# A two-way row scan: waits put onto instructions, the upward row added by VectorE, GpSimd held behind VectorE's parts

### What does this kernel compute?

```python
def _L0_conv_ref(fea, W, b):
    Wm = W[:, :, (KH - 1) // 2, 0]          # the middle tap
    def step(carry, x):
        new = relu(einsum('oc,ncw->now', Wm, carry) + b) + x
        return (new, new)
    xs = moveaxis(fea, 2, 0)
    _, ys = scan(step, xs[0], xs[1:])
    down = concatenate([xs[:1], ys])
    _, ys2 = scan(step, down[-1], down[:-1], reverse=True)
    return moveaxis(concatenate([ys2, down[-1:]]), 0, 2)

out = x + _L0_conv_ref(group_norm(x, 32 groups, eps=1e-5), W, b)
```

### Which lines change?

`products` sets its wait for the low part straight ahead of the matmul and takes the count down with a later matmul, on semaphores that alternate by step, in place of a separate decrement. In `add_terms` and `split_high` two waits change places. The upward row is scaled and added to x by one VectorE instruction (`add_row`) in place of ScalarE's `unscale_row` and GpSimd's addition. GpSimd's work on the row of step t waits for `window_open`, which VectorE raises after the last low part (upwards, after `add_row`); the rest of GpSimd's work is put in a new order around it.

```diff
-        plain = sb("plain", [P, 2, K, COLS])
...
-        low_ready = [sem(f"low_ready{g}") for g in range(GROUPS)]
+        low_ready = [[sem(f"low_ready{n}_{g}") for g in range(GROUPS)] for n in range(2)]
...
-        plain_ready = sem("plain_ready")
+        window_open = sem("window_open")
...
@@ -432,15 +431,21 @@
                 pool.tensor_tensor(up_add[:, :], up_far[:, :], up_near[:, :], ALU.add).then_inc(up_step, 1)
                 pool.wait_ge(up_step, 3)
 
+            def centre(t):
+
+                h = row_of(t)
+                pool.tensor_tensor(centred[:, h % 2, :, :], x[:, h, :, :], by_channel(mean), ALU.subtract).then_inc(centred_ready, 1)
+
+            def scale_rstd(j):
+
+                pool.tensor_scalar(rstd_scaled[:, j % 2, :], rstd[:, :], scales[:, j, DOMAIN:DOMAIN + 1], 1.0, ALU.mult, ALU.mult
+                                   ).then_inc(rstd_scaled_ready, 1)
+
             def normalise(t):
 
                 h = row_of(t)
                 j = segment(t)
-                pool.tensor_tensor(centred[:, h % 2, :, :], x[:, h, :, :], by_channel(mean), ALU.subtract).then_inc(centred_ready, 1)
-                if t == 0 or t % 2:
-                    pool.tensor_scalar(rstd_scaled[:, j % 2, :], rstd[:, :], scales[:, j, DOMAIN:DOMAIN + 1], 1.0, ALU.mult, ALU.mult
-                                       ).then_inc(rstd_scaled_ready, 1)
-                    pool.wait_ge(rstd_scaled_ready, j + 1)
+                pool.wait_ge(rstd_scaled_ready, j + 1)
                 pool.wait_ge(centred_ready, h + 1)
                 if t > 1:
                     pool.wait_ge(state_ready, count(t - 1, GROUPS - 1))
@@ -455,34 +460,35 @@
                 pool.tensor_scalar(added[:, t % 2, :, :], rows[:, h, :, :], back, scale_of(t, DOMAIN), ALU.mult, ALU.mult
                                    ).then_inc(added_ready, 1)
 
-            def prepare(t):
-
+            pool.wait_ge(gn_ready, 1)
+            pool.wait_ge(centred_ready, 1)
+            centre(0)
+            scale_rstd(0)
+            normalise(0)
+            place_scales(1)
+            centre(1)
+            scale_rstd(1)
+            row_gains()
+            for t in range(1, STEPS):
+                if t % 2 == 0:
+                    place_scales(segment(t + 1))
+                pool.wait_ge(window_open, t)
                 if t < DOWN:
                     normalise(t)
                 else:
                     rescale(t)
-
-            pool.wait_ge(gn_ready, 1)
-            pool.wait_ge(centred_ready, 1)
-            prepare(0)
-            place_scales(1)
-            row_gains()
-            for t in range(STEPS):
+                if t % 2 == 0 and t + 1 < DOWN:
+                    pool.wait_ge(state_ready, count(t + 1, 0))
+                if t + 1 < DOWN:
+                    centre(t + 1)
+                if t % 2 == 0 and segment(t) < ROWS_SEEN - 1:
+                    keep_norm(segment(t))
+                if t % 2 == 0 and t + 1 < DOWN:
+                    scale_rstd(segment(t + 1))
+                if t == DOWN - 1:
+                    row_bounds()
                 if measured(t):
                     next_bound(segment(t))
-                if t + 1 < STEPS:
-                    if t > 0 and t % 2 == 0:
-                        place_scales(segment(t + 1))
-                    if t > 0 and t % 2 == 0 and segment(t) < ROWS_SEEN - 1:
-                        keep_norm(segment(t))
-                    prepare(t + 1)
-                if t == DOWN - 1:
-                    row_bounds()
-                if t >= DOWN:
-
-                    pool.wait_ge(plain_ready, t - DOWN + 1)
-                    h = row_of(t - 1)
-                    pool.tensor_tensor(x[:, h, :, :], x[:, h, :, :], plain[:, t % 2, :, :], ALU.add).then_inc(out_ready, 1)
 
         @block.scalar
         def _(act):
@@ -546,22 +552,15 @@
 
             def split_high(t, g):
 
+                act.wait_ge(state_ready, count(t, g))
                 if g == 0 and t % 2:
                     act.wait_ge(shift_ready, segment(t))
-                act.wait_ge(state_ready, count(t, g))
                 act.activation(high(t, g), scaled_state(t, g), ACT.Copy, scale=shift(t)).then_inc(high_ready[g], 1)
 
             def root(j):
 
                 act.wait_ge(norm_summed, j)
                 act.activation(roots[:, j % 2:j % 2 + 1], norm_sum, ACT.Sqrt, bias=eps[:, :]).then_inc(root_ready, 1)
-
-            def unscale_row(s):
-
-                act.wait_ge(state_ready, count(s, GROUPS - 1))
-                if s > DOWN + 1:
-                    act.wait_ge(out_ready, s - DOWN - 1)
-                act.activation(plain[:, s % 2, :, :], scaled_row(s), ACT.Copy, scale=scale_of(s - 1, UNDOMAIN)).then_inc(plain_ready, 1)
 
             for t in range(STEPS):
                 if t + 1 < STEPS:
@@ -572,8 +571,6 @@
                     split_high(t + 1, 0)
                 if measured(t):
                     root(segment(t))
-                if t >= DOWN:
-                    unscale_row(t)
                 if t + 1 < STEPS:
                     split_high(t + 1, 1)
                     split_high(t + 1, 2)
@@ -669,7 +666,7 @@
                 dve.wait_ge(high_ready[g], t + 1)
                 factor = FIRST_SCALE if t == 0 else shift(t)
                 dve.scalar_tensor_tensor(out=low(t, g), in0=scaled_state(t, g), scalar=factor, in1=high(t, g), op0=ALU.mult, op1=ALU.subtract
-                                         ).then_inc(low_ready[g], 1)
+                                         ).then_inc(low_ready[t % 2][g], 1)
 
 
             for g in range(GROUPS):
@@ -688,9 +685,9 @@
 
             def add_terms(t, g):
 
+                dve.wait_ge(acc_ready, count(t, g))
                 if g == 0:
                     dve.wait_ge(added_ready, t + 1)
-                dve.wait_ge(acc_ready, count(t, g))
                 dve.tensor_reduce(total[:, blocks(g), :], by_term(t % 2, g), AXIS.X, ALU.add).then_inc(total_ready, 1)
 
             def lift(t, g):
@@ -704,6 +701,13 @@
                 dve.wait_ge(state_ready, count(STEPS, g))
                 dve.scalar_tensor_tensor(out=x[:, 0, blocks(g), :], in0=scaled_state(STEPS, g), scalar=scale_of(STEPS - 1, UNDOMAIN),
                                          in1=x[:, 0, blocks(g), :], op0=ALU.mult, op1=ALU.add).then_inc(last_out, 1)
+
+            def add_row(s):
+
+                dve.wait_ge(state_ready, count(s, GROUPS - 1))
+                row = x[:, row_of(s - 1), :, :]
+                dve.scalar_tensor_tensor(out=row, in0=scaled_row(s), scalar=scale_of(s - 1, UNDOMAIN), in1=row, op0=ALU.mult, op1=ALU.add
+                                         ).then_inc(out_ready, 1)
 
             power(1)
             for t in range(STEPS - 1):
@@ -718,6 +722,9 @@
                 if measured(t):
                     power(segment(t) + 1)
                 low_part(t + 1, 2)
+                if t + 1 >= DOWN:
+                    add_row(t + 1)
+                dve.sem_inc(window_open, 1)
             for g in range(GROUPS):
                 add_terms(STEPS - 1, g)
                 lift(STEPS - 1, g)
@@ -779,9 +786,9 @@
 
             def products(t, kg, og, waited):
 
-                if kg not in waited:
-                    pe.wait_ge(low_ready[kg], 1)
-                    pe.sem_inc(low_ready[kg], -1)
+                first = kg not in waited
+                if first:
+                    pe.wait_ge(low_ready[t % 2][kg], 1)
                     waited.add(kg)
                 for w in (w_lo, w_hi):
                     for k in range(BOUNDS[kg], BOUNDS[kg + 1]):
@@ -789,6 +796,8 @@
                             done = pe.matmul(acc(t, o), weights(w, o, k), moving(t, k), start=False,
                                              stop=(kg == GROUPS - 1 and w is w_hi and k == K - 1 and o == BOUNDS[og + 1] - 1),
                                              skip_group_check=True)
+                            if first and w is w_lo and k == BOUNDS[kg] and o == BOUNDS[og] + 1:
+                                done.then_inc(low_ready[t % 2][kg], -1)
                 return done
 
             def sum_norm():
```

### Where does the old version spend its time?

How to read it: one execution, slowest core, us unless ns; L and a number is a source line. 1 busy time by engine, 2 the same in 40 slices (tenths; PEclk the granted TensorE clock), 3 DMA queues, 4 the chain that set the end, 5 groups by cost and what they waited for, 6 DMA issues and landing times. The chain is left out here.

```text
span 400.0 us, 27361 instructions; the slowest of 8 cores (397.5 to 400.0 us)
## 1 busy us (share of the span) xinstructions
PE 348.7 (87%) x12196; PEld 332.5 (83%) x12196; DVE 274.0 (69%) x980; ACT 215.7 (54%) x594; POOL 173.0 (43%) x430
## 2 busy tenths in 40 slices
PE   0035799999999999999999899999999999999996
PEld 0023589999999999999999898998998998998996
DVE  2669767666676666766667667667666766766765
ACT  2079524555555555455554565665566565565662
POOL 1049365535355364453634434334325335334332
PEclk9999999999999999999999999999999999999999
DMA  7999400000000000000000000000000000000001
GB/s 211 320 342 324 167 4 4 0 1 0 0 0 1 2 0 0 0 1 0 1 0 2 10 30 20 30 30 20 30 30 25 26 30 30 20 31 30 20 30 41
DMA packets 10103, 18.59 MB, mean 46 GB/s; under 512 B 1248, under 2 KB 7776, under 8 KB 9696
## 3 DMA queue, kind: packets, MB, share of 16 engines
q1 hardware_dynamic: 9936, 18.35, 14.1%
q10 hardware_dynamic: 144, 0.00, 0.0%
HBM read 13.64 MB, written 4.72 MB: 46 GB/s over the span
## 5 line engine op out<-in xcount | busy, mean ns | idle before, releaser
L789 PE MATMUL bank<-parts,w_lo 128*128 128x48 f16 x6016 | 282.8, 183 | 14.4 <-PEq L784 10.6
L789 PE MATMUL bank<-parts,w_hi 128*128 128x48 f16 x6016 | 277.5, 183 | 0.0
L789 PEld LDWEIGHTS bank<-parts,w_lo 128*128 128x128 f16 x6016 | 212.8, 96 | 24.6 <-issue 16.6
L789 PEld LDWEIGHTS bank<-parts,w_hi 128*128 128x128 f16 x6016 | 211.2, 96 | 0.0
L694 DVE TENSOR_REDUCE total<-bank 128x72 f32<-128x144 f32 (+1 forms) x282 | 82.2, 291 | 87.9 <-PE bank L789 54.2
L509 ACT ACTIVATE bank<-seeds,scales 128x432 f32<-128x432 f32 x94 | 57.7, 614 | 30.8 <-POOL scales L365 30.8
L552 ACT ACTIVATE parts<-rows,unscale 128x72 f16<-128x72 f32 (+1 forms) x69 | 24.0, 348 | 36.4 <-DVE rows L699 36.4
L485 POOL TENSOR_TENSOR x<-x,plain 128x192 f32<-128x192 f32 x47 | 27.6, 588 | 36.0 <-ACT plain L564 36.0
L552 ACT ACTIVATE parts<-rows,shifts 128x72 f16<-128x72 f32 (+1 forms) x72 | 25.1, 348 | 30.5 <-DVE rows L699 28.3
L424 POOL TENSOR_SCALAR bound<-roots,scales,down_add 128x1 f32<-128x1 f32 x22 | 9.5, 432 | 74.0 <-ACT roots L557 74.0
L699 DVE SCALAR_TENSOR_TENSOR risen<-total,added 128x72 f32<-128x72 f32 x141 | 38.0, 269 | 3.3
(11 more groups left out here) (121 smaller groups left out, 243.3 us busy)
## 6 DMA issues: line engine op xcount, KB each, us to landing
x<-x_own SPq DMA_DIRECT2D x3, 1536.0 KB, 22.0
out<-x SPq DMA_DIRECT2D x48, 96.0 KB, 1.6
w_raw<-w_t SPq DMA_DIRECT2D x8, 512.0 KB, 9.8
far<-x_far SPq DMA_DIRECT2D x7, 576.0 KB, 30.4
far<-x_far SPq DMA_DIRECT2D x3, 192.0 KB, 19.0
bias_sb<-bias ACTq DMA_DIRECT2D x1, 4.0 KB, 5.6
```

Of the source, the lines that this page charges most:

```text
L789: done = pe.matmul(acc(t, o), weights(w, o, k), moving(t, k), start=False, stop=(kg == GROUPS - 1 and w is w_hi and k == K - 1 and o == BO ...
```

### How long did it take before?

| What | Before |
|---|---|
| Time, median of 3 (lowest, highest) | 401.96 us (401.74, 402.02) |
| Profiled execution: its time, its span on the slowest core | 401.93 us, 400.0 us |
| Spans of the 8 cores | 397.5 to 400.0 us |
| Granted TensorE clock | 0.999 to 1.0 |
| Busy: PE, PEld, DVE, ACT, POOL | 348.7, 332.5, 274.0, 215.7, 173.0 us |
| DVE waits for PE's results (L694) | 54.2 us, 72 waits |
| DVE waits for POOL's `added` (L694 <- L455) | 20.1 us, 22 waits |
| DVE low part L671, 72 wide and 48 wide: risen with unscale | mean 406 ns, x69 |
| DVE low part L671, 72 wide and 48 wide: risen with shifts | mean 281 ns, x69 |
| POOL addition L485 | mean 588 ns, x47 |
| POOL upward row L455 | mean 497 ns, x47 |
| ACT unscaled row L564 | mean 440 ns, x46 |

### Did it help?

Run time went down by 5.1%.

The kernel after takes 381.21 us (median of 4, 380.9 to 381.46) against 401.85 us (401.45 to 402.02) of the kernel before on the same chip: ratio 0.9487, 95% interval 0.9471 to 0.9504, 20.6 us less. The range of 377 to 395 us holds it; the likeliest value, 386.5 us, is 5.3 us too high.

The account below looks back on a forecast made before the run. The prediction took TensorE to bound the steps, slowed by gaps in which it waits for the next parts. Its terms, 9 + 3.5 + 5 - 2, about 15.5 us, gave 386.5 us, range 377 to 395.

Parts of the forecast that it names:

- term of 9 us: Upward steps: taking POOL's addition and ScalarE's unscaling out saves 0.4 us per upward pair, about 9 us.
- charge of 2 us: Loss set against the gains: POOL's upward row starts only after the added row, so `added` comes later; 2 us.
- 0.41 us of idle: Upward, before TensorE starts group 1 at 301.82: idle put down to its sequencer, in the largest gap.
- downward term: Downward steps: holding POOL back keeps its centring off the low parts, perhaps 0.15 us per pair, 3.5 us.
- term of the waits: Late-event waits move onto the reduction, high part and weight load: about 0.1 us in half of 94 steps, 5 us.
- price of a hand-over: Wait latency saved at each hand-over, estimated at 0.05 us, with two on the chain in a step with a gap.
- forecast sum of 15.5: All terms together, 9 + 3.5 + 5 - 2, about 15.5 us less, so 386.5 us.
- the way to a slower kernel: Window opens only after the added row, `added` some 0.4 us late in nearly every step: about 406 us; slower 0.07.

### Why was the prediction right, and where its sum was off?

The prediction said that TensorE waits in gaps for the next parts of the state, and that the change closes them in three ways: POOL no longer meets DVE's upward low part (9 us), POOL's centring no longer meets the downward one (3.5 us), the waits cost less (5 us); a later `added` would give back 2 us. That made 386.5 us. Measured: 381.21 against 401.85 us, ratio 0.9487 (0.9471 to 0.9504).

**The main cause is that POOL's row work no longer lengthens DVE's two-input operations on the way to TensorE's next products.** With all waits put back as they were and only this part kept, the kernel took 385.67 us, 16.0 of the 20.6 us. The hold and the new order of POOL's work were not tried alone on the kernel before. ScalarE's unscaling, which the change also takes out, was not on the way: before, it ended at 300.36, 0.01 us after the lift (300.12 + 0.23) for which the next high part waits, and that part started at 300.38.

The waits are the second cause: alone on the kernel before they gave 389.08 us, 12.6 us less, but behind the first part only 4.5 us more. The two do not add up (28.6 against 20.6 us). The overlap is largest upwards: there the waits alone took a pair of steps from 7.44 to 7.09 us, but behind the first part only from 7.00 to 6.93 us, as one start of every pair then waits for POOL's row.

**The upward collision was there, but its term of 9 us and the charge of 2 us were both too small.** The prediction took the 0.41 us of idle for the gap, which was 0.57 us (301.02 + 0.23 to 301.82). With the waits put back it was 0.01 us (303.94 + 0.23 to 304.18): 0.56 us per pair, or 13 us over 23.5 pairs. In the same run the gap ahead of the step after new scales grew from 0.20 us (304.04 + 0.10 to 304.34) to 0.38 us (306.41 + 0.10 to 306.89), which takes back about 4 us. In all, an upward pair took 7.00 us against 7.44 us before, 0.44 us or 10.3 us, where the prediction had 9 - 2 = 7 us.

Part of the gain needs the addition off POOL: with the row back on ScalarE and POOL, behind the hold, the kernel took 386.19 us, 5.0 us more than after. There the 48-wide lift beside the addition took 0.42 us in place of 0.21, and in the other step of the pair the powers operation waited for POOL's `bound`, its input, which stood behind the addition.

**The step that failed most is the size of the downward term: 3.5 us.** With the waits put back a downward pair took 6.82 us against 7.13, 0.31 us or 7.3 us in all. The prediction looked for collisions of POOL's centring with the low part, which changed only from 313 to 294 ns. The time was in two other DVE operations of the same chain: the powers operation, which makes the new scales, went from 451 to 157 ns per pair, the narrow lift (128x48) from 289 to 208 ns twice per pair. Both stood in the timeline of before, beside POOL's `centred` and `added`:

```profile
154.49 0.51 POOL L439 TENSOR_TENSOR centred<-x,mean 128x192 f32<-128x192 f32 x1
...
154.68 0.37 DVE L699 SCALAR_TENSOR_TENSOR rows<-total,added 128x48 f32<-128x48 f32 x1
...
155.07 0.56 POOL L447 TENSOR_TENSOR added<-centred,rstd_scaled 128x192 f32<-128x192 f32 x1
...
155.18 0.47 DVE L685 SCALAR_TENSOR_TENSOR powers<-bound,flips 128x5 int32<-128x5 int32 x1
```

TensorE's gap ahead of the second group, which waits behind this lift, fell from 0.18 us (155.00 + 0.23 to 155.41) to 0.02 us with the waits put back; the gap ahead of the third, behind the powers operation, from 0.11 us (155.63 + 0.23 to 155.97) to 0.01 us. With the hold on POOL taken out the kernel took 386.53 us, and a downward pair 7.00 us against 6.72.

These collisions have a rule in the Trainium skill, page SBUF — State Buffer, section Who interferes with whom: a DVE instruction with two SBUF inputs contends with a GpSimd instruction that reads SBUF, and on trn2 a tensor_reduce never does. The traces agree with that rule: the two-input low part took 0.67 us beside POOL's addition and 0.28 us without it, the 48-wide reduction about 0.25 us either way. The reduction here reads PSUM and not SBUF, so no run tells the operation from the place of its input.

**The term of the waits, 5 us, came close to what they add in the end (4.5 us) by luck.** The price of a hand-over was put at 0.05 us; no run shows that figure. Two runs on the kernel before, each with one kind of wait changed, gave 6.0 us (TensorE's wait) and 5.8 us (the order of the waits on DVE and ScalarE). TensorE starts 0.05 us after the low part in place of 0.14, the high part 0.02 us after the lift in place of 0.10. A price that was too low and an overlap that was left out made up for each other.

Term by term the gains are 10.3 upwards, 7.3 downwards and 4.5 us of waits, 22.1 us against a forecast sum of 15.5. That is 1.5 us over the measured 20.6, as a single pair of steps stands for all of them in each direction.

**The charge of 2 us for a later `added`, and the way to a slower kernel.** The prediction feared that the window opens only when DVE's added row is finished. In the trace after, POOL's upward row starts at 304.92 and the added row at 304.97 (297.98 and 298.04 in the pair before): the count that opens the window does not wait for the operation ahead of it in DVE's program. The Trainium skill, page Advanced Engine Details and Errata, section Sequencer Loop, has the engine's instructions pushed into a queue where they wait, while control instructions are run by the sequencer; the trace agrees, by these 0.05 us. The row even starts before the last low part ends (304.78 + 0.27). POOL and the added row then run side by side, at 0.68 and 0.42 us, where DVE has nothing more urgent to do. The hold itself costs nothing upwards: without it a pair takes 6.95 us against 6.93.

`added` does come later where new scales are made, but for another reason: the added row meets POOL's `shifts`, an operation on one element per partition, which then takes 0.41 us. The kernel after, then the kernel before:

```profile
301.49 0.41 DVE L709 SCALAR_TENSOR_TENSOR x<-risen,scales,x 128x192 f32<-128x192 f32 x1
...
301.54 0.41 POOL L366 TENSOR_TENSOR shifts<-scales 128x1 f32<-128x1 f32 x1
```

```profile
302.11 0.19 POOL L367 TENSOR_TENSOR shifts<-scales 128x1 f32<-128x1 f32 x1
```

From the start of `scales` to that of the row it is 0.66 us (301.27 to 301.93) against 0.45 us before (301.83 to 302.28). With the row back on ScalarE and POOL, `shifts` took 0.19 us and the stretch 0.44 us again.

So DVE does wait for `added` after the change. The chain of waits of the kernel after, from an upward step's narrow lift to the next step's first products (start us, us, what):

```profile
300.70 0.21 DVE risen L696
300.90 0.20 DVE parts L668
301.11 0.09 DVE powers L682
...
301.27 0.20 POOL scales L364
...
301.54 0.09 POOL shifts L366
301.63 0.30 issue
301.93 0.51 POOL added L460
...
302.47 0.02 DVEq L690
...
302.53 0.32 DVE total L691
...
302.87 0.25 DVE risen L696
...
303.14 0.36 ACT parts L558
...
303.53 0.30 DVE parts L668
...
303.88 0.20 PE bank L796
```

What is left of the upward loss is here: in every second upward step new scales and then the row go through POOL before DVE may reduce, and TensorE stands idle ahead of 303.88, for 0.22 us by the profile and 0.37 us from the pace of its products (303.41 + 0.10 to 303.88). It lies inside the 6.93 us of an upward pair, which has 0.21 us over a downward one. Here the row is the late event, and the new order of the reduction's waits makes it the instruction of its own (L690): from the end of `added` to the reduction it is 0.09 us, and 0.03 us in the run with the old waits (304.87 + 0.50 to 305.40). The old order for the reduction alone, and another place for the added row, were not tried.

### What carries over to other kernels?

Look at every DVE operation on the chain with two SBUF inputs that is longer in some steps than in others, and at what POOL does at that moment: the mean of a group split by shape shows it (208 against 289 ns for the narrow lift), the mean over shapes shows less (223 against 252 ns). Look also at what an operation meets where it is moved to: the added row on DVE made POOL's `shifts` longer, 0.41 us in place of 0.19, on the chain. A fix of collisions and a fix of waits on the same loop are not to be added up; measure each alone and on top of the other. Order two waits ahead of one instruction so that the one that comes last in time stands first in the program, and drop a separate decrement ahead of a matmul: here that was worth 0.08 to 0.09 us at each hand-over. Check again after the change which of the two comes last.

### What was not expected of the hardware?

- The order of two waits ahead of one instruction, both needed and one of them long fulfilled, changes the delay: 0.10 or 0.02 us from the lift to the high part, 5.8 us over the kernel for the two places together. The wait that stands second is an instruction of its own in the profile (21 ns on DVE); why the delay is longer than that, the runs do not show.
- A count raised by DVE's program lets POOL start before the DVE operation ahead of it in that program (304.92 against 304.97 us).
- Beside a POOL operation even a 5-element DVE operation with two inputs takes 451 ns in place of 157.
- It goes both ways: beside DVE's added row POOL's one-element `shifts` takes 0.41 us in place of 0.19, and POOL's row 0.68 us in place of 0.49.
